# Loading the last two output-weight chunks whole in a decoder layer, and multiplying them as two 256-column products

**Trace summary.** One profiled execution on the slowest core, in us unless ns is written; L12 is line 12 of the kernel. 1 busy time (PEld: TensorE's weight loads), 2 busy tenths in 40 slices (PEclk: granted clock), 3 DMA queues, 4 the chain that ended last, 5 costly groups with the idle time before them and its releaser, 6 DMA issues.

```text
span 132.5 us, 2347 instructions; the slowest of 8 cores (130.6 to 132.5 us)
## 1 busy us (share of the span) xinstructions
PE 101.9 (77%) x978; PEld 61.0 (46%) x978; DVE 41.8 (32%) x119; ACT 27.9 (21%) x69; POOL 13.8 (10%) x30
## 2 busy tenths in 40 slices
PE   0599999999405776969698998886349968778991
PEld 0244543443204414828274947655123927354590
DVE  0400345066940102345353232525002132501152
ACT  0320101052460001021322132321100132132320
POOL 3030000006686000000000000000000000000050
PEclk9999999999995555599999999999975799999998
DMA  3986999999999999999999999999999999999202
GB/s 105 281 251 191 305 320 304 341 349 329 331 326 366 326 356 344 336 339 336 341 336 344 317 341 331 341 329 319 346 324 344 336 341 339 283 254 292 81 0 79
DMA packets 8162, 39.28 MB, mean 296 GB/s; under 512 B 1394, under 2 KB 1778, under 8 KB 4180
## 3 DMA queue, kind: packets, MB, share of 16 engines
q1 hardware_dynamic: 7440, 38.87, 88.9%
q10 hardware_dynamic: 708, 0.22, 0.8%
HBM read 38.82 MB, written 0.26 MB: 295 GB/s over the span
## 4 chain that ended last, share of the span: by engine, by line
PE 47%; DMA 38%; issue 7%; DVE 4%; ACT 1%; DVEq 0%
DMA weights<-chunk 35%; PE bank L581 12%; PE bank L684 8%; PE bank L719 6%; PE bank L574 4%; PE bank L780 3%; DMA w_sb<-w 3%; PE bank L600 3%; PE bank L611 3%; PE bank L606 3%; DVE g_rows L512 2%; PE bank L735 2%; ACT g_turned L383 1%; PE bank L595 1%; PE bank L656 1%
## 5 line engine op out<-in xcount | busy, mean ns | idle before, releaser
L684 PE MATMUL bank<-weights,ctx_tail_sb 128*32 128x128 f32 x512 | 20.2, 302 | 10.1 <-issue 7.7
L684 PEld LDWEIGHTS bank<-weights,ctx_tail_sb 128*32 128x32 f32 x512 | 15.4, 120 | 15.1 <-issue 13.3
L581 PE MATMUL bank<-w_sb 128*128 128x512 f32 x32 | 16.2, 666 | 4.7 <-DMA w_sb<-w 4.7
L719 PE MATMUL bank<-weights,k_turned 128*32 128x512 f32 x64 | 10.8, 732 | 3.1 <-DMA weights<-chunk 3.1
L581 PEld LDWEIGHTS bank<-w_sb 128*128 128x128 f32 x32 | 6.7, 216 | 12.6 <-issue 7.9
L719 PE MATMUL bank<-weights,v_turned 128*32 128x128 f32 (+1 forms) x112 | 9.7, 417 | 3.4 <-DMA weights<-chunk 3.3
L780 PE MATMUL bank<-g_turned,q_turned 128*128 128x128 f32 x64 | 9.8, 302 | 2.1 <-ACT g_turned L383 2.1
L735 PE MATMUL bank<-prob_turned,vo_rows 128*128 128x128 f32 x64 | 11.0, 304 | 0.3 <-ACT vo_rows L392 0.3
L324 POOL TENSOR_TENSOR x_lo<-x_turned,x_hi 128x256 fp32r<-128x256 f32 x2 | 1.5, 736 | 85.0 <-ACT x_hi L416 85.0
L780 PEld LDWEIGHTS bank<-g_turned,q_turned 128*128 128x128 f32 x64 | 8.7, 211 | 3.0 <-ACT g_turned L383 1.8
L735 PEld LDWEIGHTS bank<-prob_turned,vo_rows 128*128 128x128 f32 x64 | 9.1, 209 | 1.8 <-issue 1.2
(11 more groups left out here) (103 smaller groups left out, 105.8 us busy)
## 6 DMA issues: line engine op xcount, KB each, us to landing
weights<-chunk SPq DMA_DIRECT2D x30, 1024.0 KB, 24.7
w_sb<-w SPq DMA_DIRECT2D x4, 512.0 KB, 7.3
weights<-chunk SPq DMA_DIRECT2D x8, 256.0 KB, 23.5
sp_mask<-sparse_mask SPq DMA_DIRECT2D x1, 1024.0 KB, 14.2
ffn_w<-ffn_weight SPq DMA_DIRECT2D x1, 1024.0 KB, 16.8
bias_tail_sb<-bias_tail SPq DMA_DIRECT2D x1, 512.0 KB, 20.6
x_rows<-x SPq DMA_DIRECT2D x1, 256.0 KB, 4.2
out<-gelu_rows SPq DMA_DIRECT2D x2, 128.0 KB, 1.8
```

Of the source, the lines that this page charges most:

```text
L581: mm = pe.matmul(mix_ps[c][:], w12_sb[:, d, 0, cols(c)], w12_sb[:, d, 1, :], start=d == 0, stop=d == DC - 1)
L684: mm = pe.matmul(dst[group_rows(j), 0:P], ctx_of[:, c, :], w[:, c, j, :], start=c == 0, stop=c == DC - 1)
L719: mm = pe.matmul(dst[group_rows(j), at], rows[:, group_rows(j)], w[:, j, of_axis, :], start=True, stop=True)
```

**Starting point.**

- median of 3 runs: 134.51 us (134.37 to 135.75)
- profiled execution: 134.29 us; span of its slowest core (core 3) 132.5 us
- spans of the 8 cores: 131.9, 130.7, 130.9, 132.5, 130.6, 132.2, 132.3, 130.6 us
- TensorE busy: 101.9 us, 77% of the span
- DMA: 39.28 MB, mean 296 GB/s
- chain that ended last: PE 47%, DMA 38% (of which weights<-chunk 35%), issue 7%, DVE 4%

**Task.**

```python
x = x + gelu(layernorm(x) @ ((w1 @ w2.T) * sparse_mask) + b2)          # 8 x 128 x 512
h = rmsnorm(layernorm(x)) * ln_weight                                  # 32 heads of 128
q, k, v = h @ w_q.T, ctx @ w_k.T, ctx @ w_v.T
p = softmax(q @ k.T + position_bias, masked)
x = x + layernorm(x) + (p @ v) @ w_out.T
x = x + layernorm(x) @ weight.T + bias + lora(layernorm(x))
```

**Modification.** The last two chunks are loaded by one transfer each, with the semaphores of the ring, as all others are. Each is multiplied as two products of 256 columns (columns 0 to 255 and 256 to 511), whose four results lie in four banks. ScalarE copies the first half of each chunk and VectorE the second, 256 columns at a time. The order of additions around them changes accordingly, and the product of the second chunk no longer waits for a copy of the first.

```diff
--- before.py
+++ after.py
@@ -27,6 +27,7 @@
 
 CORES = 8
 P = 128
+LAST_PARTS = (((0, 1), (2, 3)), ((0, 1), (2, 3)))
 TAIL = 32
 EPS = 1e-5
 MASKED = 1e30
@@ -138,7 +139,7 @@
         g_ps, vo_ps, g_turn_ps, s_ps, k_ps, v_ps = bank[2:8]
         prob_turn_ps = s_ps
 
-        last_vo_ps, x2_ps, f_ps = (vo_ps, g_ps, g_turn_ps, s_ps), (vo_ps, g_ps), (k_ps, v_ps)
+        last_vo_ps, x2_ps, f_ps = (vo_ps, g_turn_ps, g_ps, s_ps), (vo_ps, g_ps), (k_ps, v_ps)
 
 
         w12_in = [sem(f"w12_in{c}") for c in range(DC)]
@@ -146,7 +147,6 @@
         ctx_in, bias_in, ffn_w_in = sem("ctx_in"), sem("bias_in"), sem("ffn_w_in")
         full_ctx_in, full_bias_in = sem("full_ctx_in"), sem("full_bias_in")
         weights_in = [sem(f"weights_in{i}") for i in range(RING)]
-        last_in = [[sem(f"last_in{w}_{c}") for c in range(DC)] for w in range(2)]
         out_stored = sem("out_stored")
 
 
@@ -175,7 +175,7 @@
         prob_turn_done, prob_turn_copied = sem("prob_turn_done"), sem("prob_turn_copied")
         vo_done, vo_copied = sem("vo_done"), sem("vo_copied")
         last_vo_done = sem("last_vo_done")
-        last_vo_copied = [sem(f"last_vo_copied{c}") for c in range(DC)]
+        last_vo_copied = [sem(f"last_vo_copied{i}") for i in range(4)]
 
 
         x2_turn_done, x2_turn_copied = sem("x2_turn_done"), sem("x2_turn_copied")
@@ -196,6 +196,10 @@
         def each_row(ap, n):
 
             return ap.unsqueeze(2).to_broadcast([P, ap.shape[1], n])
+
+        def last_part(w, c):
+
+            return w * len(LAST_PARTS[0]) + [c in columns for columns in LAST_PARTS[w]].index(True)
 
         def place(kind, n):
             return ORDER.index((kind, n))
@@ -236,14 +240,7 @@
                 if n >= RING:
 
                     sp.wait_ge(chunk_used, n - RING + 1)
-                if n < len(ORDER) - 2:
-                    sp.dma_start(weights[:, n % RING, :], chunks[n]).then_inc(weights_in[n % RING], 16)
-                else:
-
-                    for c in range(DC):
-                        quarter = slice(c * D, (c + 1) * D)
-                        sp.dma_start(weights[:, n % RING, quarter],
-                                     chunks[n][:, quarter]).then_inc(last_in[n - len(ORDER)][c], 16)
+                sp.dma_start(weights[:, n % RING, :], chunks[n]).then_inc(weights_in[n % RING], 16)
                 if n == 0:
                     sp.dma_start(bias_of[fast], bias_tail).then_inc(bias_in, 16)
             for i in range(2):
@@ -393,14 +390,13 @@
 
 
                 n = new_chunk(plan, plan.units - 1)
-                for w in range(2):
-                    for c in (0, 2):
-                        act.wait_ge(last_vo_done, DC * w + c + 1)
-                        act.copy(vo_rows[:, cols(c)], last_vo_ps[c][:, cols(c)]).then_inc(last_vo_copied[c], 1)
-                        if n is not None and (w, c) == (0, 0):
-                            act.wait_ge(v_turn_done, n + 1)
-                            act.copy(v_turned[:, n % 2, 0:plan.per_chunk, :].rearrange("p j t -> p (j t)"),
-                                     v_ps[:, 0:width]).then_inc(v_turn_copied, 1)
+                for w, part in ((0, 0), (1, 2)):
+                    act.wait_ge(last_vo_done, part + 1)
+                    act.copy(vo_rows[:, half_of(0)], last_vo_ps[part][:, half_of(0)]).then_inc(last_vo_copied[part], 1)
+                    if n is not None and w == 0:
+                        act.wait_ge(v_turn_done, n + 1)
+                        act.copy(v_turned[:, n % 2, 0:plan.per_chunk, :].rearrange("p j t -> p (j t)"),
+                                 v_ps[:, 0:width]).then_inc(v_turn_copied, 1)
 
             general = branch(act)
             with act.If(general):
@@ -515,10 +511,9 @@
                     if u < plan.units:
                         softmax(plan, u)
 
-                for w in range(2):
-                    for c in (1, 3):
-                        dve.wait_ge(last_vo_done, DC * w + c + 1)
-                        dve.tensor_copy(vo_rows[:, cols(c)], last_vo_ps[c][:, cols(c)]).then_inc(last_vo_copied[c], 1)
+                for part, at in ((1, half_of(1)), (3, half_of(1))):
+                    dve.wait_ge(last_vo_done, part + 1)
+                    dve.tensor_copy(vo_rows[:, at], last_vo_ps[part][:, at]).then_inc(last_vo_copied[part], 1)
 
             def softmax(plan, u):
                 parts = score[:].rearrange("p (r k) -> p r k", k=plan.keys)
@@ -628,16 +623,11 @@
                     to_free[0] -= 1
                     ins.then_inc(chunk_used, 1)
 
-            def chunk(kind, n, quarter=None):
+            def chunk(kind, n):
 
 
                 at = place(kind, n)
-                if at < len(ORDER) - 2:
-                    pe.wait_ge(weights_in[at % RING], 16 * (at // RING + 1))
-                else:
-                    for c in range(DC):
-                        if quarter is None or quarter == c:
-                            pe.wait_ge(last_in[at - len(ORDER)][c], 16)
+                pe.wait_ge(weights_in[at % RING], 16 * (at // RING + 1))
                 return weights[:, at % RING, :]
 
             def rows_of_x2(i):
@@ -706,11 +696,12 @@
                     pe.wait_ge(v_copied, n + 1)
                     turn(v_ps, v_rows, plan.per_chunk).then_inc(v_turn_done, 1)
 
-                def by_weights(dst, kind, turned, u, quarter=None):
+                def by_weights(dst, kind, turned, u, columns=None):
 
                     n, j = divmod(u, plan.per_chunk)
-                    w = chunk(kind, n, quarter).rearrange("p (c j t) -> p j c t", c=DC, j=4)
-                    at, of_axis = (slice(0, D), slice(0, DC)) if quarter is None else (cols(quarter), quarter)
+                    w = chunk(kind, n).rearrange("p (c j t) -> p j c t", c=DC, j=4)
+                    of_axis = slice(0, DC) if columns is None else slice(columns[0], columns[-1] + 1)
+                    at = slice(of_axis.start * P, of_axis.stop * P)
                     rows = of_unit(plan, turned, u)
                     if plan.heads == 1:
                         mm = pe.matmul(dst[:, at], rows, w[:, j, of_axis, :], start=True, stop=True)
@@ -720,7 +711,7 @@
                                            stop=True)
                             if j < plan.heads - 1:
                                 frees(mm)
-                    if (u + 1) % plan.per_chunk == 0 and quarter is None:
+                    if (u + 1) % plan.per_chunk == 0 and columns is None:
                         used(1)
                     return mm
 
@@ -794,13 +785,13 @@
 
 
 
-                def last_by_weights(w, c):
-                    if w == 1:
-                        pe.wait_ge(last_vo_copied[c], 1)
-                    by_weights(last_vo_ps[c], "o", v_turned, plan.units - 2 + w, c).then_inc(last_vo_done, 1)
+                def last_by_weights(w, i):
+                    columns = LAST_PARTS[w][i]
+                    part = last_part(w, columns[0])
+                    by_weights(last_vo_ps[part], "o", v_turned, plan.units - 2 + w, columns).then_inc(last_vo_done, 1)
 
                 def add_last(w, c):
-                    pe.wait_ge(last_vo_copied[c], w + 1)
+                    pe.wait_ge(last_vo_copied[last_part(w, c)], 1)
                     return add_unit(plan.units - 2 + w, c)
 
 
@@ -811,23 +802,17 @@
                 if m is not None:
                     pe.wait_ge(v_turn_copied, m)
                 last_by_weights(0, 0)
-                last_by_weights(0, 1)
                 if m is not None:
                     turn_values(m)
-                add_last(0, 0)
-                last_by_weights(0, 2)
-                add_last(0, 1)
-                last_by_weights(0, 3)
-                add_last(0, 2)
+                last_by_weights(0, 1)
+                for c in range(DC):
+                    add_last(0, c)
                 if m is not None:
                     pe.wait_ge(v_turn_copied, m + 1)
                 last_by_weights(1, 0)
-                add_last(0, 3)
                 last_by_weights(1, 1)
                 add_last(1, 0)
-                last_by_weights(1, 2)
                 add_last(1, 1).then_inc(x2_turn_done, 1)
-                last_by_weights(1, 3)
                 add_last(1, 2)
 
                 pe.wait_ge(ffn_w_lo_done, DC)
```

**After the run.** Slower: a run takes 1.2% more time than it did.

| | before | changed |
|---|---|---|
| median of 20 runs | 135.17 us (133.98 to 138.93) | 136.55 us (135.53 to 137.06) |
| ratio | 1 | 1.0125, 95% interval 1.0101 to 1.015 |
| profiled execution | 134.29 us | 136.66 us |
| span of the slowest core | 132.5 us | 134.7 us |

The change makes the kernel 1.25% slower, about 1.7 us. (The ratio leaves out executions in which one die ran at a lower clock than the other, which is why it isn't the quotient of the medians.) A second series of 12 runs gave 1.0073 (1.0035 to 1.011): slower again, by somewhat less.

What follows compares the result with a forecast made beforehand. It took the last weight transfers and the tail behind them as the bound: last chunk whole at 122.4 us, transpose near 124.9 us, 1.15 us earlier. Two thirds counted, 0.75 us, gave 133.8 us, range 132.6 to 135.0 us.

Steps and rivals of the forecast that it cites:

- The end hangs on the last chunk.: End of the profiled core: the last weight wait ends at 122.90 us, then TensorE runs gapless to the transpose at 126.06 us.
- The way to a slower kernel that I named: Dip has another cause: last chunk whole only at 124.0 us, transpose 0.5 us later, 135.0 us in all; no own chance.
- The 2 KB runs cause the dip, and without them the last chunk is whole at 122.4 us.: Last weight loads: short runs cut 342 GB/s to 208 for 4 us from 114 us; without them, last chunk whole at 122.4.
- 1 us for the slowest queue: End of the last chunk's load: about 1 us added to 121.4 us, the time from bytes at 342 GB/s, giving 122.4 us.
- Two products of 256 columns are 0.3 us shorter per chunk than four of 128.: TensorE products of each of the last two chunks: full width 1.07 us against 1.4 us for four quarters, 0.3 us less.
- the 0.6 us counted: Product time saved on TensorE over the last two chunks, some 0.6 us, taken as the gain on cores bound by TensorE.

**Why the prediction was wrong.**

The prediction was 133.8 us with a range up to 135.0 us; the kernel took 136.55 us, 1.25% more than before.

**Main cause.** The kernel got slower because TensorE now waits for the whole first one of the two last 1 MB chunks of output weights before it can start any product of it, and because its clock falls behind this wait. Before the change the first quarter of that chunk was complete at 118.2 us in the mean of the cores, 0.6 us before TensorE was through with the work ahead, and only one core waited for it. Now the product needs the whole chunk, complete at 120.7 us, and TensorE stood idle for 1.45 to 2.1 us on six of eight cores. The first product started 2.0 us later (120.83 against 118.82 us), the shorter chain behind it gave back 0.6 us (5.43 against 6.05 us in the mean, waits and clock included), and the transposes back to rows started 1.4 us later. These are single executions: in a second one of the changed kernel the two delays were 1.6 and 1.1 us. The second part of the cost is the granted clock: behind the wait it fell to 0.50 on two or three cores, and the same chain took 6.3 us instead of 5.05 us. With 1.3 us of useless multiplications in the wait the changed kernel went from 1.0073 to 0.9998 of the kernel before, so this part is about 1.0 us, in that series the whole loss: there, what the waiting itself costs and what the shorter products give back came out even. With both waits taken away (products from a chunk that was already there) the changed kernel was at 0.9867 (0.9778 to 0.9955).

**"The end hangs on the last chunk."** This is the step that failed. The prediction read the wait on the last chunk in the old chain, let the end follow from when that chunk is whole, and had no term for the chunk before it, whose first quarter alone used to be needed. After the change that chunk's wait ended last (121.58 us on the profiled core), and 6.35 us of work at a partly lower clock stood behind it. The whole last chunk, complete at 124.04 us on that core, was in time for its product at 125.07 us, and on seven of eight cores no product waited for it. The way to a slower kernel that I named, the last chunk whole only at 124.0 us and the transposes 0.5 us later, met the landing time on this core by luck: that landing held nothing up, and the cost was larger and came from elsewhere.

**"The 2 KB runs cause the dip, and without them the last chunk is whole at 122.4 us."** The first half held. With whole loads the cores took in 340 GB/s in their mean between 114 and 118 us, with quarters 264, and with quarter loads put back into the changed kernel 284. The second half failed too, though the end did not depend on it. I divided bytes by the mean rate and added 1 us for the slowest queue, a figure that no row had shown. On the profiled core the middle engine was done at 120.7 us and the last at 124.04 us, 3.3 us behind. The mean over the cores was 123.2 us, where it had been 123.5. The same lag is what makes the wait for the first chunk: fifteen engines had landed by 118.91 us, before TensorE was free at 119.67 us, and the sixteenth at 121.58 us. A semaphore of a transfer counts all sixteen engines, and the time saved was mostly saved on those that nobody waits for: in the mean of the cores the middle engine ended the last chunk 0.86 us earlier than before, the last engine 0.26 us. The Trainium skill says why one straggler is enough ("DMA: Bandwidth & Descriptors", section "Why a DMA increments its semaphore by 16 and not by 1"): the engines finish independently, and only the full count means that all data has landed. The trace agrees: sixteen separate landings per chunk, up to 5.5 us apart in the changed kernel's profiled execution.

**"Two products of 256 columns are 0.3 us shorter per chunk than four of 128."** This held: from the first product to the transposes the chain took 5.05 us where nothing waited and the clock stayed up, against 5.78 us before. That is 0.7 us, near the 0.6 us counted. But it was counted as a gain off the end, and it is one only when the data is there. The form also moves work behind the last data. After the last quarter of the first chunk came, the old kernel had 3.78 us of work left before the transposes, since three quarters had been multiplied already; 256-column products on quarter loads had 4.41 us, the same on a whole load 5.05 us, and quarter products on a whole load 5.78 us. The last data of that chunk came at 120.5 to 120.7 us in all four. The measured ratios were 1, 1.013, 1.0125 and 1.042: the ends stand in that order, and the middle two can't be told apart. So the 256-column form is not innocent: with the quarter loads put back it still cost 1.3% (136.15 us), with no lower clock behind the first product on any core. How much of that is the 0.6 us of work moved behind the data, and how much the wider spread of the cores, was not taken apart, and so it stays open why the quarter loads gave nothing back.

**The clock** was not in the sum at all. The old rows showed a full clock at the end, and nothing asked whether a new idle time would change that, although the old trace had such a case further ahead: on core 1 TensorE waited 2.30 us for a chunk up to 107.12 us, and its granted clock was 0.61 in the mean from 108 to 112 us. The Trainium skill ("TensorE: Matmul & The Clock Gate", Part 1) says that an idle array drops to half rate. The rows here agree in part: 0.50 was granted behind 2.56 us of waiting in the kernel with whole loads and quarter products, but core 2 of the changed kernel kept the full clock behind a wait of 2.08 us. The kernel with whole loads and quarter products is the clearest case: 1.042, and 1.015 with the useless multiplications in the wait.

**What to carry to other kernels.**

At the end of a stream, price a load by when its slowest DMA engine lands and by the work still undone at that moment, not by mean bandwidth: a shorter product or a faster transfer is worth nothing if work that could run on early pieces moves behind the last one. When two transfers in a row lose their pieces, work out both waits, since the earlier may bind. And when a change opens an idle time on TensorE ahead of dense work, count the chance of a lower clock behind it: here waits of about 2 us were followed by one on two or three of eight cores, and five useless multiplications in the gap took 0.75% off.

**What the runs showed of the hardware.**

- The sixteen DMA engines of one core landed their shares of one chunk 2.7 to 5.5 us apart (the chunk ahead of the last two, one execution of the changed kernel) at the end of a stream of 1 MB loads. On core 3 one engine landed its share of the first of the last two chunks at 121.58 us, when fourteen of the sixteen had landed theirs of the next. A load in quarters and a load in one piece completed at about the same time (120.73 and 120.69 us, the latter in an execution in which the chunk ahead came 0.47 us later).
- Between 114 and 118 us the cores took in 208 to 299 GB/s where the stretch held the first 2 KB runs, and 315 to 360 GB/s with 8 KB runs alone. On the core with 208 the next 3 us gave 340 GB/s. Why the short runs are slow only at their start was not tried.
- A wait of about 2 us was followed by the lower clock on some cores and not on others: 2.05 us on core 3 with a fall, 2.08 us on core 2 of the same execution without one, with 0.95 and 0.93 us of work in the three microseconds from 119 to 122. What decides between them is open. With five small multiplications in the wait, no core of either filled run of the changed kernel needed more than 5.6 us behind the first product unless it also waited for data there (5.05 us at the full clock, 5.6 us on two cores at 0.81).
